# Two of a head's eight shares added on GpSimd before TensorE turns and sums them

**Trace summary.** One profiled execution on the slowest core, in us unless ns is written; L12 is line 12 of the kernel. 1 busy time (PEld: TensorE's weight loads), 2 busy tenths in 40 slices (PEclk: granted clock), 3 DMA queues, 4 the chain that ended last, 5 costly groups with the idle time before them and its releaser, 6 DMA issues.

```text
span 405.1 us, 7049 instructions
## 1 busy us (share of the span) xinstructions
PE 354.5 (87%) x2125; PEld 259.7 (64%) x2125; DVE 217.8 (54%) x622; ACT 175.9 (43%) x497; POOL 224.0 (55%) x358
## 2 busy tenths in 40 slices
PE   0789999899859999999998999996999999997670
PEld 0365578799737877888885777763666666664220
DVE  1910478788617777778756342222555555553080
ACT  0212445566532344433562222221677767765053
POOL 6300578677636666776527877760345445544182
PEclk9989999999969999999996999998999999998897
DMA  6950089811135344544232499647999889762693
GB/s 225 331 180 2 0 320 364 315 41 39 40 94 131 96 118 115 126 125 122 69 66 55 118 252 244 186 158 94 167 175 173 173 173 170 179 143 80 216 317 104
DMA packets 88907, 61.76 MB, mean 152 GB/s; under 512 B 60344, under 2 KB 82280, under 8 KB 88872
## 3 DMA queue, kind: packets, MB, share of 16 engines
q1 hardware_dynamic: 80472, 35.34, 39.0%
q0 software_dynamic: 6736, 22.84, 16.3%
q10 hardware_dynamic: 1664, 3.15, 2.2%
HBM read 22.48 MB, written 26.24 MB: 120 GB/s over the span
## 4 chain that ended last, share of the span: by engine, by line
PE 59%; POOL 15%; DMA 12%; issue 6%; DVE 4%; ACT 2%; SPq 1%; ACTq 0%; POOLq 0%
POOL xsd L1666 7%; PE p_t L859 7%; PE p_o L715 7%; PE p_k L837 6%; PE p_qs L837 6%; PE p_k L697 3%; DMA x1d<-x1r 3%; DMA xp<-xsd 3%; PE p_k L698 3%; PE p_k L699 3%; DMA xall<-in_x_dram 2%; PE p_qs L847 2%; PE p_k L574 2%; PE p_qs L616 2%; PE p_qs L647 2%
## 5 line engine op out<-in xcount | busy, mean ns | idle before, releaser
L1673 POOL DMA_INDIRECT ypd<-room,idw x47 | 45.1, 960 | 58.8 <-ACT room L1455 58.8
L859 PE MATMUL p_t<-roomy 88*128 x282 | 39.4, 276 | 1.5 <-ACT room L1455 1.5
L1666 POOL DMA_INDIRECT xsd<-w13room,pos x32 | 31.0, 967 | 9.7 <-issue 8.5
L1564 POOL TENSOR_TENSOR room<-ctxr 128x768 f32<-128x768 f32 x16 | 27.3, 1706 | 8.3 <-PE p_k L699 8.1
L1506 POOL TENSOR_TENSOR kbd<-shared_room,cst 128x512 f32<-128x512 f32 x16 | 16.7, 1049 | 25.2 <-ACT shared_room L1301 21.3
L859 PEld LDWEIGHTS p_t<-roomy 88*128 88x128 bf16 x282 | 26.6, 98 | 6.2 <-issue 2.3
L745 PE MATMUL p_qs<-sw13s,xp 128*128 128x352 bf16 x96 | 30.1, 324 | 0.0
L745 PE MATMUL p_k<-sw13s,xp 128*128 128x352 bf16 x96 | 30.0, 324 | 0.0
L837 PE MATMUL p_k<-w13room,xp 128*128 x144 | 26.4, 321 | 3.7 <-DMA xp<-xsd 3.2
L837 PE MATMUL p_qs<-w13room,xp 128*128 x138 | 25.2, 320 | 1.8 <-DMA xp<-xsd 1.1
L820 PE MATMUL p_o<-sw2s,shT 128*128 128x256 f32 (+1 forms) x96 | 24.1, 388 | 0.6 <-ACT shT L1431 0.6
(11 more groups left out here) (255 smaller groups left out, 908.9 us busy)
## 6 DMA issues: line engine op xcount, KB each, us to landing
xsd<-room POOLq DMA_DIRECT2D x3, 2352.0 KB, 15.2
w13room<-ypd SPq DMA_DIRECT2D x16, 256.0 KB, 5.6
ctxr<-in_ctx_dram SPq DMA_DIRECT2D x16, 192.0 KB, 3.0
w13room<-in_w_dram SPq DMA_DIRECT2D x16, 176.0 KB, 3.1
xsd<-room POOLq DMA_DIRECT2D x1, 2156.0 KB, 27.8
xall<-in_x_dram SPq DMA_DIRECT2D x4, 512.0 KB, 10.4
w13room<-in_xT_dram ACTq DMA_DIRECT2D x4, 512.0 KB, 5.1
toe<-kerd SPq DMA_DIRECT2D x16, 128.0 KB, 3.3
```

The costliest lines, as they stand in the source:

```text
L859: last = pe.matmul(p_ye, hp[j][:, q, k, :], w2s[:, bass.ds(e, 1), k, :].rearrange("p o n -> p (o n)"), start=(q == 0 and k == 0), stop=(q ...
L1564: last = g.tensor_tensor(part(o, 0, oc, (HB, 3), (1, HB)), part(k, 0, kc, (0, 3), (1, HB)), part(k, 0, kc, (B, 3), (1, HB)), ALU.mult)
L1666: g.indirect_dma_start(xsd, bass.IndirectOffsetOnAxis(pos[:, n:n + 1], 0), parts32[:, b, :], None).then_inc(scattered[k], 16)
L1673: g.indirect_dma_start(ypd, bass.IndirectOffsetOnAxis(idw[:, t, 0:1].bitcast(U32), 0), ys[k][:, :], None).then_inc(ys_stored[k], 16)
```

**Starting point.**

| | before |
|---|---|
| median of 3 runs | 404.97 us (404.41 to 408.01) |
| profiled execution: its own time, span | 406.98 us, 405.1 us |
| TensorE (PE) busy | 354.5 us, 87% |
| GpSimd (POOL) busy | 224.0 us, 55% |
| VectorE (DVE) busy | 217.8 us, 54% |
| ScalarE (ACT) busy | 175.9 us, 43% |
| chain that ended last | PE 59%, POOL 15%, DMA 12%, issue 6%, DVE 4% |

**Reference program.**

```python
def _L0_xattn_ref(k, v, q, ssm_kernel, D, head_dim):   # k = v = ctx
    kv = jnp.einsum('bhil,bhjl->bijhl', k_, v_)
    ...
    y = jnp.fft.irfft(kv_f * kernel_f, n=fft_size)[..., :L]     # a causal convolution
    out = y + kv * D[None, None, None, :, None]
    out = jnp.einsum('bijhl,bhil->bjhl', out, q_)
...
x = _layernorm(x + _L0_xattn_ref(ctx_2048, ctx_2048, x, ...), axis=-1)
```

**Change tried.** For heads 0 to 14, GpSimd adds share 1 of `prod` onto share 0 in place, for both halves of the columns, as soon as VectorE has written them (`join`). TensorE waits for that and turns and sums seven shares instead of eight, fourteen matmuls instead of sixteen; the last head keeps eight. In GpSimd's order the addition for head h-1 stands after both multiplications of head h. Three semaphores of the mixer's layernorm are dropped, and those of the attention's layernorm go on counting in their place.

```diff
+        joined = sem("joined")
-        stats2 = sem("stats2")
-        mv2_ready = sem("mv2_ready")
-        rstd2_ready = sem("rstd2_ready")
...
             def turn_back(h, j):
 
                 pe.wait_ge(wrapped, h + 1)
+                kept = [k for k in range(DIAG + TURNS) if k != 1 or h == HEADS - 1]
+                if h < HEADS - 1:
+                    pe.wait_ge(joined, h + 1)
                 if not (known(h) and h < 1):
                     pe.wait_ge(res2_ready, h)
                 for c in range(C):
-                    for s in range(DIAG + TURNS):
+                    for s in kept:
                         last = pe.matmul(p_back[:, c * P:(c + 1) * P], shares(prod[j], c, s), ident,
                                          start=(s == 0), stop=(s == DIAG + TURNS - 1), is_transpose=True)
...
-                v.wait_ge(stats2, b + 1)
+                v.wait_ge(stats_ready, B + b + 1)
...
             def norm2(b, j):
-                g.wait_ge(mv2_ready, b + 1)
+                g.wait_ge(mv_ready, B + b + 1)
...
+            def join(h, j):
+
+                g.wait_ge(prod_done, h * 2 + 1)
+                o = prod[j].rearrange("p (c n) -> p c n", c=C)
+                g.tensor_tensor(o[:, :, 0:HB], o[:, :, 0:HB], o[:, :, HB:2 * HB], ALU.add).then_inc(joined, 1)
...
                 if h >= 1:
                     multiply(h, 0, j)
                     multiply(h, 1, j)
+                    join(h - 1, 1 - j)
```

More of the change, by code:

```diff
@@ L1055, in stats_of2 @@
                 v.wait_ge(res2_ready, b + 1)
-                v.bn_stats(stats[:, :], res2[j][:, :]).then_inc(stats2, 1)
+                v.bn_stats(stats[:, :], res2[j][:, :]).then_inc(stats_ready, 1)
             def spread2(b, j):
-                v.bn_aggr(mv[j][:, :], stats[:, :]).then_inc(mv2_ready, 1)
+                v.bn_aggr(mv[j][:, :], stats[:, :]).then_inc(mv_ready, 1)
             def scores_in(b):
@@ L1135, in _ @@
             stats_of2(last, 1)
-            v.wait_ge(stats2, HEADS)
+            v.wait_ge(stats_ready, B + HEADS)
             v.wait_ge(shift2_ready, last - 1)
@@ L1596, in norm2 @@
                 g.wait_ge(pool, 2 * B + 2 * b + 1)
-                g.tensor_tensor(rstd[j][:, :], vare[:, :], half[:, 1:2], ALU.pow).then_inc(rstd2_ready, 1)
+                g.tensor_tensor(rstd[j][:, :], vare[:, :], half[:, 1:2], ALU.pow).then_inc(rstd_ready, 1)
                 g.wait_ge(pool, 2 * B + 2 * b + 2)
-                g.wait_ge(rstd2_ready, b + 1)
+                g.wait_ge(rstd_ready, B + b + 1)
                 g.tensor_tensor(shift2[j][:, :], negmean[:, :], rstd[j][:, :], ALU.mult).then_inc(shift2_ready, 1)
```

**Predicted.** TensorE was taken to set the pace, with a two-head loop behind it; 0.9 us from four heads and 1.2 us from eleven make 2.1 us, the addition costing nothing. Predicted: 402.9 us, range 401.0 to 405.2.

**Effect.** Run time went down by 0.63%.

The kernel with the change takes 403.64 us (median of 11 runs, 401.98 to 405.04) against 405.59 us before (11 runs taken beside it). The two medians lie 1.95 us apart; the ratio taken over all these runs is 0.9937, 95% interval 0.9909 to 0.9966, so 2.6 us faster, between 1.4 and 3.7 us.

The account below looks back on a forecast made before the run.

Parts of the forecast that it names:

- TensorE's saving: In the turning back on TensorE: two of sixteen matmuls fewer in fifteen heads, 0.22 us a head, 3.3 us if TensorE alone bound.
- The loop: From x2's turning through ScalarE, VectorE, GpSimd, convolution and one turning back: 11.15 us per two heads, leaving 0.11 us a head.
- The split of the heads: In the mixer: first four heads, without stall, gain 0.22 us each (0.9 us), the other eleven 0.11 each (1.2 us).
- The addition: On GpSimd after its last multiplication: like a multiplication of 0.73 us, fits into 1.41 us of waiting for VectorE, costs nothing.
- The way to a slower end: GpSimd's addition does not fit, pushes the normalization some 0.5 us in twelve heads: 6 us lost, 409 us; slower by over 1% 0.04.

**Why the prediction was right, and where a term was off.**

It forecast 402.9 us from 404.97, a gain of 2.1 us, in three steps: TensorE saves 0.22 us in each of fifteen heads; a loop over two heads halves that once the loop binds; GpSimd's addition costs nothing. The measured gain is 2.6 us (1.4 to 3.7), of which the trace shows 1.97 us where the change acts. That is the mixer's stretch, from the start of head 1's convolution to the turning of x2 of head 12: 81.11 us before, 79.14 after.

- **TensorE's saving, right.** A head's turning back falls from 1.75 to 1.53 us. With the loop cut, by letting ScalarE write x2 ahead of its copy of the turned x2, the change is worth 3.25 us in the stretch (77.65 against 74.40 us), against 15 x 0.22 = 3.3.
- **The loop, right; this is the main cause of the size.** The way from one turning of x2 to the end of TensorE's wait before a later convolution took 6.26 us before and after, since it runs through ScalarE, VectorE and GpSimd, and only what follows it on TensorE became shorter, 4.67 for 4.89 us. Two heads went from 11.15 to 10.93 us, not to 10.7. TensorE's waits before the convolution grew from 2.5 to 3.7 us. With ScalarE's two instructions in the other order these waits were gone, and both the kernel before (402.39 us) and the changed one (397.28 us) became faster.
- **The split of the heads, a little off.** It let four heads gain 0.22 us and eleven 0.11, 2.1 us. The first turning back inside the loop's shadow is already that of head 3: three heads gain 0.22 us, and of the other twelve every second one, nine times 0.22 us or 2.0, and the stretch shows 1.97.
- **The addition, right.** It takes 0.73 us, as the multiplication of equal size does, in 1.4 us of waiting, of which 0.51 us is left in the tighter of two heads. Without it, with share 1 left out of the sum, the stretch took 79.13 us instead of 79.14. With it, but all eight shares turned, the stretch took 81.09 us, as before.
- **The way to a slower end did not come.** That was an addition slowed beside VectorE, or starting late, which pushes the normalization back. It starts right behind the multiplication and takes the expected time, and VectorE was not slowed beside it either: its residual takes 415 ns on average with the change and 416 without. The Trainium skill (GPSIMD Engine Reference, Specifications) says that GpSimd shares its SBUF interfaces with VectorE, and names instructions of VectorE in a two-port mode or with two inputs in SBUF as those that contend; this residual reads PSUM for one of its two, so the trace doesn't contradict it but doesn't try the case of two inputs in SBUF.
- **What stays open.** The 0.6 us between 1.97 us in the stretch and 2.6 us for the whole kernel lie within the interval. With the addition in place but all eight shares turned, the kernel was 0.5 to 2.0 us faster than before without a gain in the stretch; what made that, the three semaphores fewer or something else, is not known. So the whole times bear out the forecast only within about a microsecond, and that the total came so near to 2.1 us is in part luck; the size rests on the stretch.

**What to carry to other kernels.**

When a busy engine's work is shortened, look at whether a wait ends just where another engine's chain arrives, and count how often the shortened instruction lies in that loop: here once in two heads, so that it gave half. A loop through engines that each keep their program's order can be cut by swapping two independent instructions on one of them. Here the swap of the copy of the turned x2 and the writing of x2 on ScalarE was worth more (79.14 - 74.40 = 4.74 us in the stretch, in the changed kernel) than the 3.3 us of work taken away from TensorE. Moving a link to a later place in the order can close a new loop, as GpSimd's normalization behind its multiplications did: 407.4 us.

**What was not expected of the hardware.**

Nothing in the rate of the instructions. Sixteen turning matmuls of 128x128 fp32 pass in 1.75 us, 0.11 us each, though each one's record lasts 273 ns: what a matmul less is worth is the distance between them. TensorE was granted its full clock over 142 to 204 us (1.00 in the windows before and after), with 1.5 to 1.75 us of each 5.5 us in transposing matmuls.
